# Cross-attention and mixture of experts: another order of keys, queries, values and turns of h on one core

**Profiler page.** One profiled execution on the slowest core, in us unless ns is written; L12 is line 12 of the kernel. 1 busy time (PEld: TensorE's weight loads), 2 busy tenths in 40 slices (PEclk: granted clock), 3 DMA queues, 4 the chain that ended last, 5 costly groups with the idle time before them and its releaser, 6 DMA issues.

```text
span 171.0 us, 4387 instructions
## 1 busy us (share of the span) xinstructions
PE 162.9 (95%) x1696; PEld 135.8 (79%) x1696; DVE 138.2 (81%) x398; ACT 115.5 (68%) x225; POOL 74.4 (43%) x123
## 2 busy tenths in 40 slices
PE   7997989999999999979999899999999999999983
PEld 5885769879878799679798677769986988797783
DVE  0567958879979899999899899899899983696563
ACT  3058698967977869649699678479485938744810
POOL 2332580584680792794893805242842042024000
PEclk9999999999999999999999999999999999999999
DMA  6989421010010020000000000000012003001103
GB/s 184 370 272 373 179 66 60 2 62 3 4 63 0 4 61 4 4 0 0 6 0 4 0 6 0 0 0 4 2 50 73 4 0 123 0 4 57 65 2 123
DMA packets 7205, 9.55 MB, mean 56 GB/s; under 512 B 657, under 2 KB 5137, under 8 KB 7185
## 3 DMA queue, kind: packets, MB, share of 16 engines
q1 hardware_dynamic: 6896, 8.76, 15.4%
q10 hardware_dynamic: 288, 0.52, 0.8%
HBM read 7.18 MB, written 2.10 MB: 54 GB/s over the span
## 4 chain that ended last, share of the span: by engine, by line
PE 79%; DVE 11%; ACT 3%; POOL 2%; issue 2%; POOLq 0%; DVEq 0%
PE bank L275 42%; PE bank_s L275 18%; PE bank L528 11%; DVE p_sb L844 3%; PE bank L285 2%; PE bank L453 2%; DVE gc_lo L1045 1%; PE bank L516 1%; DVE y_sb L888 1%; DVE ctxn L859 1%; PE bank_s L528 1%; PE bank L519 1%; DVE g_sb L1039 1%; DVE ctxn L863 1%; PE bank L472 1%
## 5 line engine op out<-in xcount | busy, mean ns | idle before, releaser
L677 ACT ACTIVATE e_sb<-bank_s 128x512 f32<-128x512 f32 x32 | 17.5, 603 | 4.5 <-PE bank_s L275 3.8
L749 ACT ACTIVATE g_sb<-bank_s,const_sb 128x512 f32<-128x512 f32 x16 | 11.0, 687 | 13.9 <-PE bank_s L275 13.7
L844 DVE TENSOR_SCALAR p_sb<-e_sb,e_cap 128x512 f32<-128x512 f32 x32 | 18.8, 620 | 2.0 <-ACT e_sb L677 1.9
L637 ACT ACTIVATE qbd<-bank,bq_place,const_sb 128x256 f32<-128x256 f32 x30 | 14.5, 562 | 8.4 <-PE bank L275 8.3
L275 PE MATMUL bank_s<-qbd,kt_sb 64*128 64x128 f32 x256 | 18.6, 285 | 1.3 <-issue 1.1
L275 PEld LDWEIGHTS bank_s<-qbd,kt_sb 64*128 64x128 f32 x256 | 15.6, 187 | 4.5 <-issue 3.3
L649 ACT ACTIVATE kt_sb<-bank,bk_par,const_sb 128x256 f32<-128x256 f32 x30 | 14.8, 601 | 5.3 <-PE bank L275 5.3
L275 PE MATMUL bank<-wo_sb,ctxn 128*128 128x256 f32 x64 | 15.9, 392 | 0.0
L528 PE MATMUL bank<-wup_hi,gc_hi 128*128 128x256 f32 x60 | 14.7, 285 | 0.0
L528 PE MATMUL bank<-wup_lo,gc_hi 128*128 128x256 f32 x60 | 14.3, 280 | 0.0
L667 ACT ACTIVATE vbd<-bank 64x256 f32<-64x256 f32 x32 | 12.1, 377 | 2.1 <-PE bank L275 1.8
(11 more groups left out here) (175 smaller groups left out, 470.1 us busy)
## 6 DMA issues: line engine op xcount, KB each, us to landing
ctx_sb<-in_ctx_t SPq DMA_DIRECT2D x8, 256.0 KB, 2.8
out_y<-y_sb SPq DMA_DIRECT2D x7, 256.0 KB, 2.2
x_sb<-in_x SPq DMA_DIRECT2D x1, 1024.0 KB, 5.8
x_sb<-in_x SPq DMA_DIRECT2D x2, 256.0 KB, 4.9
x_sb<-in_x SPq DMA_DIRECT2D x1, 512.0 KB, 6.5
wdn_sb<-in_wdn SPq DMA_DIRECT2D x1, 512.0 KB, 6.3
wup_sb<-in_wup SPq DMA_DIRECT2D x1, 512.0 KB, 7.0
bgb_sb<-in_rows_bgb SPq DMA_DIRECT2D x1, 384.0 KB, 5.6
```

Source lines behind the costliest of these rows:

```text
L637: done = nc.scalar.activation(qbd[:, slot, hf, j, :], src, ACT.Identity, bias=bq_place[:, hf, j:j + 1], scale=place[:, j:j + 1])
L677: nc.scalar.activation(e_sb[:, b % 2, :].rearrange("p (h r q) -> p r h q", h=KT, r=2), src[:, b % 2], ACT.Exp, scale=SCORE_SCALE).then_inc ...
L749: nc.scalar.activation(g_sb[:, m, :], b_d[m % 2][:, :], ACT.Gelu, bias=vec_sb[:, C_BD + m:C_BD + m + 1]).then_inc(g_ready, 1)
L844: V.tensor_scalar(p_sb[:, b, :, :, :].rearrange("p h j s -> p (h j s)"), e_sb[:, b % 2, :], e_cap[:, bass.ds(c * BPC + b, 1)], E_LO, ALU.m ...
```

**Timings so far.**

| what | value |
|---|---|
| time, median of 3 | 173.45 us (172.97 to 173.58) |
| profiled execution, its time / span in the trace | 173.15 / 171.0 us |
| busy TensorE / VectorE / ScalarE / GpSimd | 162.9 / 138.2 / 115.5 / 74.4 us |
| granted TensorE clock, mean | 0.998 |
| a middle round, from first scores to first scores (37.35 to 48.61 in the chain of waits) | 11.26 us |
| TensorE busy in 0 to 15 / 15 to 30 us | 12.81 / 14.32 us |
| TensorE busy in 30 to 45, 45 to 60, 60 to 75 us | 15.00, 15.00, 13.71 us |
| TensorE busy in the last 11 us | 7.96 us |
| one cap on VectorE (L844), mean | 0.620 us |
| four turns of h (L285) in the chain | 0.59 us |
| 32 products of `weigh` for two sequences (53.82 us in the timeline) | 0.65 us |

**Task.**

```python
h = layernorm(x)
q, k, v = h @ Wq.T + bq, ctx @ Wk.T + bk, ctx @ Wv.T + bv       # ctx: 64 keys for each sequence
p = softmax(where(mask, clip(q @ k.T / 4, -50, 50), -50))       # per head
delta = rs * ((p @ v) @ Wo.T + bo)
x = x + layernorm(delta) * gamma + beta
h2 = layernorm(x)
w = top2 of softmax(h2 @ gate.T), scaled to sum 1
x = x + sum_e w_e * (gelu(h2 @ wd_e + bd_e) @ wu_e + bu_e) + gelu(h2 @ ws_d + bs_d) @ ws_u + bs_u
```

**Change tried.** TensorE projects keys, queries and values of round c + 1 together, between the two halves of the scores (in rounds 1 to 6), and turns h ahead of the denominators. The values get a PSUM bank of their own, and the output projection shares the queries' bank until the last two rounds. ScalarE copies the values before the second pair of exponentials, and rounds the turned h before it places the keys. VectorE takes the rest of the turned h at the end of a round instead of the start of the next. In the opening, Wk is loaded first behind the context and x on the other queue, and the first queries are projected before the second keys. GpSimd computes statistics of x in fewer, earlier rounds, takes the rest of the context before the second normalisation's coefficients, and adds beta to the last two rounds later. In the last expert group the combine weights are spread one product earlier.

```diff
@@ queues
             load_ctx(0)
-            nc.sync.dma_start(xs[:, 0:TPC], xv[:, 0:TPC]).then_inc(x0_in, 16)
+            nc.sync.dma_start(wk_sb[:, :, :], wk).then_inc(wk_in, 16)
             nc.sync.dma_start(const_sb[:, :], ident_d).then_inc(ident_in, 16)
+            nc.sync.dma_start(wq_sb[:, :, :], wq).then_inc(wq_in, 16)
             load_ctx(1)
-            nc.sync.dma_start(wq_sb[:, :, :], wq).then_inc(wq_in, 16)
...
-            nc.scalar.dma_start(wk_sb[:, :, :], wk).then_inc(wk_in, 16)
+            nc.scalar.dma_start(x_sb[:, 0:TPC * H].rearrange("p (n d) -> p n d", d=H),
+                                x.rearrange("(n p) d -> p n d", p=P)[:, 0:TPC]).then_inc(x0_in, 16)
@@ TensorE, attend and project_out
                     keys(c + 1)
                     queries(c + 1)
+                    if c == 1:
+                        pe.wait_ge(w_hi_ready, 3)
+                        pe.wait_ge(w_rest, 1)
+                    values(c + 1)
...
                 weigh(c, 1)
                 if c:
                     project_out(c - 1)
-                if nxt:
-                    if c == 1:
-                        pe.wait_ge(w_hi_ready, 3)
-                        pe.wait_ge(w_rest, 1)
-                    values(c + 1)
-                else:
+                if c == 0:
+                    values(1)
+                elif not nxt:
                     shared_and_gates(0)
                 weigh(c, 2)
                 weigh(c, 3)
-                denominators(c)
                 if c + 2 < NCH:
                     transpose_h(c + 2)
-                elif not nxt:
+                denominators(c)
+                if not nxt:
                     logits_to_tokens(0)
...
                 pe.wait_ge(ctxn_ready, c + 1)
-                if c:
+                if c < NCH - 2:
+                    pe.wait_ge(qt_ready, c + 2)
+                else:
                     pe.wait_ge(t_ready, c)
@@ TensorE, opening
-            values(0)
+            values(0, range(1))
             pe.wait_ge(ident_in, 16)
             transpose_h(0)
+            values(0, range(1, BPC // 2))
+            pe.wait_ge(wq_in, 16)
+            first_queries()
             pe.wait_ge(k0_ready, 2)
             keys(1)
-            pe.wait_ge(wq_in, 16)
-            first_queries()
@@ TensorE, last group (mix)
                 down(g, 0)
+                if not nxt:
+                    combine_to_rows(g)
                 down(g, 1)
...
+                else:
+                    broadcast_combine(g)
                 down(g, 2)
@@ ScalarE, attend
                 if nxt:
                     take_q(c + 1, (c + 1) % 2)
+                if 0 < c and nxt:
+                    take_v(c + 1)
                 exp(c, 2)
                 exp(c, 3)
...
                 elif nxt:
+                    if c < NCH - 2:
+                        take_ht(c + 2)
                     take_k(c + 1)
-                    take_v(c + 1)
...
-                if 0 < c < NCH - 2:
-                    take_ht(c + 2)
@@ VectorE, attend
-                if c and not last:
-                    rest_of_ht(c + 1)
                 cap(c, 0)
...
                 if c:
                     delta_stats(c - 1)
+                if c < NCH - 2:
+                    rest_of_ht(c + 2)
                 divide(c)
@@ GpSimd
-STATS_IN = {1: 3, 3: 4, 4: 5}
+STATS_IN = {1: (3, 4), 3: (5,)}
...
+                for n in STATS_IN.get(c, ()):
+                    coef_x(n)
+                if 0 < c < NCH - 2:
+                    rest_of_ctx(c + 2)
                 if c in DELTA_IN:
                     coef_y(DELTA_IN[c])
-                if 0 < c < NCH - 2:
-                    rest_of_ctx(c + 2)
...
             rest_of_shared(0)
+            add_beta(NCH - 2)
+            add_beta(NCH - 1)
+            exp_difference(1)
```

More of the change, by code:

```diff
@@ L145, in xattn_moe @@
         banks = [*low, b_rows[:, 0:512], b_rows[:, 512:1024], *high]
-        b_t, b_q, b_k, b_s, b_pv, b_den, b_o = (banks[0], banks[1], banks[2], banks[3:5], banks[5],
+        b_t, b_q, b_k, b_s, b_pv, b_den, b_v = (banks[0], banks[1], banks[2], banks[3:5], banks[5],
                                                 banks[6], banks[7])
+        b_o_of = (b_q,) * (NCH - 2) + (b_v,) * 2
         b_q0 = (banks[6], banks[5])
-        b_k0 = (b_k, b_o)
+        b_k0 = (b_k, b_q)
         b_sg, b_gt, b_d, b_bc = banks[1], banks[2], banks[3:5], banks[5:7]
@@ L313, in queries @@
             def queries(c):
-                pe.wait_ge(vbd_ready, c)
+                if c > 2:
+                    pe.wait_ge(t_ready, c - 2)
                 if c == 1:
@@ L341, in values @@
                 if c:
-                    pe.wait_ge(qt_ready, c)
+                    pe.wait_ge(vbd_ready, c)
+                if c == 1:
+                    pe.wait_ge(bias_ready, 1)
                 hi, lo, n = ctx_hi[:, c % 2], ctx_lo[:, c % 2], c % 2
                 for g in groups:
-                    o, keys_of = b_q[:, g * H:(g + 1) * H], slice(g * P, (g + 1) * P)
+                    o, keys_of = b_v[:, g * H:(g + 1) * H], slice(g * P, (g + 1) * P)
                     for k in range(KT):
@@ L384, in project_out @@
                 pe.wait_ge(ctxn_ready, c + 1)
-                if c:
+                if c < NCH - 2:
+                    pe.wait_ge(qt_ready, c + 2)
+                else:
                     pe.wait_ge(t_ready, c)
-                else:
-                    pe.wait_ge(bias_ready, 1)
                 for t in range(TPC):
                     for k in range(KT):
-                        done = matmul(b_o[:, t * H:(t + 1) * H], ctxn[:, k, t * P:(t + 1) * P],
+                        done = matmul(b_o_of[c][:, t * H:(t + 1) * H], ctxn[:, k, t * P:(t + 1) * P],
                                       wo_sb[:, k, :], k == 0, k == KT - 1)
@@ L429, in attend @@
                 weigh(c, 3)
-                denominators(c)
                 if c + 2 < NCH:
                     transpose_h(c + 2)
-                elif not nxt:
+                denominators(c)
+                if not nxt:
                     logits_to_tokens(0)
             def bias_through_wo():
+                pe.wait_ge(vbd_ready, 1)
                 for k in range(KT):
-                    done = matmul(b_o[:, 0:H], vec_sb[:, C_BV + k:C_BV + k + 1].broadcast_to([P, P]),
+                    done = matmul(b_v[:, 0:H], vec_sb[:, C_BV + k:C_BV + k + 1].broadcast_to([P, P]),
                                   wo_sb[:, k, :], k == 0, k == KT - 1)
@@ L551, in experts_up @@
                 else:
-                    add_hi(tiles[:TPC + 1], wait=True)
+                    add_hi(tiles, wait=True)
                     pe.wait_ge(gc_lo_ready, PM * (g + 1))
@@ L556, in experts_up @@
                     done.then_inc(u_psum, 1)
-                    add_hi(tiles[TPC + 1:])
                     for o, tok in tiles[TPC:]:
@@ L569, in mix @@
                     transpose_h2(2 * g + 3)
-                if g:
-                    combine_to_rows(g)
+                    if g:
+                        combine_to_rows(g)
+                else:
+                    broadcast_combine(g)
                 down(g, 2)
@@ L574, in mix @@
                     combine_to_rows(g)
-                if not nxt:
-                    broadcast_combine(g)
                 down(g, 3)
@@ L663, in take_v @@
                 to = vbd[:, c % 2].rearrange("p (g n) q r d -> p n r g q d", n=2)
-                src = b_q[:, :].rearrange("p (g r q d) -> p r g q d", g=2, r=2, d=HD)
+                src = b_v[:, :].rearrange("p (g r q d) -> p r g q d", g=2, r=2, d=HD)
                 for n in rows:
@@ L758, in mix @@
                 gelu(g, 0)
+                if not nxt:
+                    take_combine(g)
                 gelu(g, 1)
@@ L762, in mix @@
                     take_h2t(2 * g + 3)
-                if g:
-                    take_combine(g)
+                    if g:
+                        take_combine(g)
+                else:
+                    round_weighed(g, 0)
                 gelu(g, 2)
@@ L768, in mix @@
                 if not nxt:
-                    round_weighed(g, 0)
                     round_weighed(g, 1)
@@ L867, in take_delta @@
                 V.tensor_tensor(chunk(y_sb, c).rearrange("p (t d) -> p t d", d=H),
-                                b_o[:, :].rearrange("p (t d) -> p t d", d=H),
+                                b_o_of[c][:, :].rearrange("p (t d) -> p t d", d=H),
                                 wobv_sb[:, :].unsqueeze(1).broadcast_to([P, TPC, H]),
@@ L891, in add_delta @@
                 dve.wait_ge(weighed_delta, c + 1)
+                dve.wait_ge(xb_ready, c + 1)
                 for t in range(TPC):
@@ L943, in attend @@
                     dve.wait_ge(xr_in, 16)
-                if c in STATS_IN:
-                    stats_x(STATS_IN[c])
+                for n in STATS_IN.get(c, ()):
+                    stats_x(n)
                 if 0 < c < 3:
@@ L965, in bias_of_out @@
```

(19 more changed lines are left out.)

**Predicted.** TensorE, nearly gapless, sets the middle rounds' pace at 11.26 us unless ScalarE's new order exceeds it. 173.45 + 8 - 2.9 = 178.5 us; predicted 178.4, 8 in 10 between 175 and 181, 0.84 slower.

**Effect.** New time over old: 1.0423, so slower.

The changed kernel takes 180.53 us (median of 4, 180.13 to 182.02), the kernel before beside it 173.51 us (172.97 to 173.61): ratio 1.0423, 95% interval 1.0395 to 1.0451. The profiled execution of the changed kernel took 180.13 us, its span is 178.0 us, 7.0 us above the span before, at a granted clock of 1.0.

What follows compares the result with a forecast made beforehand.

Steps and rivals of the forecast that it cites:

- The ring: Rounds 1 to 5: keys placed behind the turned h's rounding, next scores waiting; about 12.8 us against 11.26, adding about 8 us.
- the gains alone: Strongest counter-case: TensorE still covers the round in 11.26 us, only gains count, about 170.8 us; faster by over 0.5%: 0.12.
- The members of the ring: Keys and queries, ScalarE's query and value copies, exponentials, cap, weighing, turn, rounding, keys placed, next scores: 12.87 us before overlap.
- The wait for the context's rest: GpSimd's split of the context no longer comes behind its statistics, which returns a 1.2 us wait.
- The opening: Queries ahead of the second keys should return about 0.7 us of the 1.1 us pause before the first scores.
- The tail: Last expert group: spreading the combine weights earlier should return about 1.0 us.
- The main term: Rounds 1 to 5: keys behind the turn lengthen each round, about 8 us added in all.

**Why the prediction was right, and where its sum was wrong.**

**The main cause, stated outright.** The changed kernel is 7 us slower because ScalarE rounds the turned h before it places the keys. The rounding has to wait for the turn, at the end of a round, and so the keys, ready long before, are placed only after it; the next scores wait 1.60 us for them in each of five rounds. With that one pair of statements swapped back and all else as changed, the kernel took 173.16 instead of 180.53 us; that is the time of the kernel before (ratio 0.9995, interval 0.9967 to 1.0023), so the rest of the change, taken together, gains nothing. With that swap alone made in the kernel before, it had five waits of 2.60 us and took 184.34 us at full clock (one execution), against 173.43.

**The ring and its length: right.** The prediction said that keys now come behind the turn, that this closes a ring of about 12.8 us around a round of 11.26, that rounds 1 to 5 have it and round 6 doesn't, and that it costs about 8 us. The trace shows 12.99 us, five waits of 1.60 us, and round 6 unchanged at 10.64 against 10.66 us. The prediction's 1.54 us over the round, taken five times, is 7.7 us, which it rounded up to 8; measured are 1.73 us a round, 8.65 in all. Its time for the gains alone, 170.8 us, is 0.25 us above its own sum, 173.45 - 2.9 = 170.55.

**The members of the ring: wrong, with the same sum.** The prediction led the ring from the queries over ScalarE's copies of queries and values, the exponentials, the last cap and the last weighing to the turn: 3.10 + 1.93 + 1.55 + 1.0 + 0.7 + 0.35 = 8.63 us. The trace led it over TensorE alone: keys, queries and values, second scores, weighing and output projection, 4.46 + 1.09 + 3.09 = 8.64 us. That the two agree is chance. ScalarE's path is real, but by an estimate from the rows (in one round the last caps ended at 59.72 us, the weighing behind them takes about 0.35, the turn began at 60.33) some 0.3 us the shorter of the two, and so it sets nothing. With the copies of the values put back behind the keys the kernel took 181.46 us and the five waits stayed 1.60 us, so the early values were no part of the cost. The failed step is that a path was summed from ScalarE's side without laying TensorE's own list beside it over the same stretch.

**The wait for the context's rest, 1.2 us to come back: right.** It is absent from the waits after. Five rounds at 12.99 instead of 11.26 us are 8.65 us more; measured are 7.13, so 1.5 us came back in these rounds, this wait and 0.3 us beside it.

**The opening, 0.7 us to come back: too small.** The opening with round 0 gave 1.47 us. The prediction priced the order of queries and second keys alone; the pause of 1.14 us before the first scores is indeed gone. It left out that h comes earlier: with x on its own queue the first normalised h is ready at 7.74 instead of 9.29 us, and its turn, now ahead of half of the values, starts at 8.50 instead of 9.92 us. No run took these apart.

**The tail, 1.0 us to come back: 0.16 us.** Spreading the combine weights earlier does take away TensorE's wait of 0.43 us for the rests of the weighed products, and VectorE's last addition ends 14.02 us after the group's first product, where it was 14.70: 0.68 us gained. But both halves' results now come at the end: the store of the first half is issued 0.65 us before that last addition ends, where it was 1.58 us, and from the last addition to the end of the span, with the stores under way, 2.66 us pass instead of 2.14. That the stores hold one another up there is argued; no run took it apart.

**What the prediction had no term for: the expert groups, 2.2 us, and round 7.** It treated GpSimd's moved additions of beta as free. Taking them out of round 7 goes with 0.64 us less there (9.11 instead of 9.75; before, two caps took 1.87 us beside them and TensorE waited 0.48 us). In group 0 they run beside VectorE's residual update and stretch its two steps from 0.87 and 0.88 us to 2.14 and 1.78 us, and TensorE waits 1.70 us; with the additions put back that wait was gone, but the additions then stretched two caps of round 7 from 0.87 to 2.44 us, that round took 10.45 us, and the kernel took 180.89 us, no less than the 180.53 of the changed one. In group 1 TensorE waits 1.02 us. There VectorE's update takes 2.28 us for its first step, beside GpSimd's split of the shared expert (134.12 to 136.16 us), which now comes right behind coefficients that wait for statistics VectorE takes only after the combine weights; no run took this one apart, so its cause is argued, not shown.

Together: opening -0.8, rounds 1 to 5 +0.3, rounds 6 and 7 -0.7, groups 0 to 2 +2.2, last group +0.8 against the prediction, that is +1.9 us on the prediction's sum of 178.5, which it put down as 178.4; measured are 180.53. The main term was right by its reason; that misses of both signs, 4.8 us taken without sign, left only 1.9 is luck, and the range of 175 to 181 held the time by 0.5 us.

**What to carry to other kernels.**

In an engine that works its list in order, place a copy by when its input is ready and who waits for it: one that waits for the end of a round doesn't belong ahead of one that the next round's start waits for. When you sum a ring, lay each engine's own list beside it over the same stretch and take the longest; a sum of the right length may still name the wrong members, and then the wrong remedy. Moving GpSimd work to another time was not free here even though GpSimd idled there: look at what VectorE does beside it, and whether anybody waits for that.

**What the runs showed that was not expected.**

TensorE's clock fell after some pauses. In the kernel before with the swap alone, TensorE stood for 2.60 us and then worked at a mean granted clock of 0.53, that is almost wholly at the lower level of 1.2 GHz, for the next 3.5 us; later it was back at 2.4 GHz. The stretches of that execution:

```profile
37.20:39.80 2.60, 0.02 (x1) 0.01 (x1) 2.34 (x4) 2.54 (x6) 2.52 (x2) 1.00 0.15 58
39.82:43.30 3.48, 3.48 (x23) 3.26 (x24) 0.90 (x3) 2.77 (x8) 0.49 (x1) 0.53 0.02 5
43.40:45.40 2.00, 2.00 (x18) 1.94 (x17) 1.93 (x5) 0.42 (x1) 0.00 (x0) 0.99 0.00 0
```

Such a round took 15.39 us instead of 13.87. It didn't follow every pause (the round from 55.21 us had 1.00 throughout) nor every execution: one of four ran at 1.0 with the same program. It also came after pauses of 1.60 us, more rarely. In the trace of the changed kernel with beta added in the old places, one of the five rounds shows it, 14.54 us instead of 13.02:

```profile
37.19:51.73 14.54, 12.94 (x161) 11.10 (x161) 10.64 (x27) 8.88 (x19) 5.63 (x9) 0.88 0.07 20
51.73:64.75 13.02, 11.42 (x160) 9.57 (x161) 11.56 (x28) 8.88 (x19) 7.84 (x14) 1.00 0.04 11
```

The changed kernel's mean clock was 1.0 in three executions and 0.979 in the fourth, its slowest at 182.02 us. The waits for keys are not the only occasion: with the keys placed ahead of the rounding, where these waits are gone, two of ten executions still had a mean clock of 0.99, and no trace shows after what. The kernel before stayed at 0.999 or 1.0 in the 13 executions beside these runs. So a new wait can cost more than its length, and differently from one execution to the next.
